# Moving the first expert group's sum, norm, squares and row transposes within the last bodies of a delta-rule attention and expert kernel

**Trace summary.** One profiled execution on the slowest core, in us unless ns is written; L12 is line 12 of the kernel. 1 busy time (PEld: TensorE's weight loads), 2 busy tenths in 40 slices (PEclk: granted clock), 3 DMA queues, 4 the chain that ended last, 5 costly groups with the idle time before them and its releaser, 6 DMA issues.

```text
span 2242.5 us, 49906 instructions
## 1 busy us (share of the span) xinstructions
PE 2184.5 (97%) x17998; PEld 1732.0 (77%) x17998; DVE 1771.3 (79%) x3235; ACT 1236.9 (55%) x3933; POOL 1172.5 (52%) x1194
## 2 busy tenths in 40 slices
PE   6899999999999999999999999999999999989998
PEld 3688888878888888888878888788888788876665
DVE  5788888888888888888878888888888888874665
ACT  4556565556656566656566665566656566542110
POOL 3455656555655556655556565556565556541000
PEclk8999999999999999999999999999999999999999
DMA  3453443434444444434343434344344443331100
GB/s 131 91 106 84 109 90 81 109 80 109 92 99 91 105 81 109 91 80 113 86 101 90 107 83 107 82 110 91 86 104 88 100 93 90 81 85 55 29 10 19
DMA packets 437604, 198.92 MB, mean 89 GB/s; under 512 B 409840, under 2 KB 415344, under 8 KB 437104
## 3 DMA queue, kind: packets, MB, share of 16 engines
q1 hardware_dynamic: 437360, 195.73, 38.8%
HBM read 92.39 MB, written 2.62 MB: 42 GB/s over the span
## 4 chain that ended last, share of the span: by engine, by line
PE 91%; DMA 4%; ACT 2%; DVE 2%; issue 1%; POOLq 0%; POOL 0%; DVEq 0%; SPq 0%; ACTq 0%
PE bank L996 18%; PE bank L1141 9%; PE bank L1023 9%; PE bank L552 5%; PE bank L1096 5%; PE bank L1123 5%; PE bank L1038 4%; DMA XT<-X 4%; PE bank L1057 4%; PE bank L1122 4%; PE bank L1047 4%; PE bank L1084 4%; PE bank L1106 4%; PE bank L1014 3%; PE bank L1131 3%; PE bank L1006 3%
## 5 line engine op out<-in xcount | busy, mean ns | idle before, releaser
L1300 DVE SCALAR_TENSOR_TENSOR conv<-bank,cw_all,conv 128x511 f32<-128x511 f32 (+2 forms) x768 | 565.1, 743 | 86.2 <-ACT conv L1189 76.8
L996 PE MATMUL bank<-xT,w_kh 128*128 128x512 f32 x1024 | 519.2, 599 | 0.4 <-ACT sqj L1212 0.4
L1240 ACT ACTIVATE X<-bank 128x512 f16<-128x512 f32 x384 | 230.3, 600 | 277.9 <-PE bank L1057 272.9
L1189 ACT ACTIVATE conv<-bank,cw_all 128x512 f32<-128x512 f32 x256 | 178.7, 698 | 243.4 <-PE bank L996 243.3
L925 POOL TENSOR_SCALAR_AFFINE_SELECT mhiT<-m32T 128x512 f16<-128x512 f32 x128 | 81.5, 637 | 385.5 <-DVE m32T L1312 385.5
L1331 DVE TENSOR_TENSOR N<-bank,lev 128x512 f16<-128x512 f32 x320 | 218.3, 682 | 76.2 <-PE bank L1047 76.1
L1141 PE MATMUL bank<-wo,ogT 128*128 128x256 f32 x1024 | 263.7, 380 | 0.7 <-ACT ogT L1258 0.7
L1023 PE MATMUL bank<-w_kh,xT 128*128 128x256 f32 x1024 | 242.7, 380 | 0.0
L1023 PEld LDWEIGHTS bank<-w_kh,xT 128*128 128x128 f32 x1024 | 185.7, 190 | 54.5 <-issue 30.1
L1141 PEld LDWEIGHTS bank<-wo,ogT 128*128 128x128 f32 x1024 | 185.1, 191 | 47.6 <-issue 30.1
L996 PEld LDWEIGHTS bank<-xT,w_kh 128*128 128x128 f32 x1024 | 165.1, 191 | 37.2 <-issue 32.1
(11 more groups left out here) (180 smaller groups left out, 5276.7 us busy)
## 6 DMA issues: line engine op xcount, KB each, us to landing
egb<-rows SPq DMA_DIRECT2D x64, 512.0 KB, 4.2
ecb<-rows SPq DMA_DIRECT2D x64, 512.0 KB, 4.0
w_kh<-w_heads SPq DMA_DIRECT2D x16, 768.0 KB, 4.7
XT<-X SPq DMA_TRANSPOSE x384, 3.0
wo_raw<-w_out SPq DMA_DIRECT2D x16, 256.0 KB, 4.8
xT<-x_cols SPq DMA_DIRECT2D x4, 512.0 KB, 7.0
xT<-gate_up SPq DMA_DIRECT2D x1, 2048.0 KB, 8.1
ecb<-x_rows SPq DMA_DIRECT2D x3, 512.0 KB, 4.0
```

The costliest lines, as they stand in the source:

```text
L996: mm = pe.matmul(PB[j % 2][:, :], w[:, k, g * P:(g + 1) * P], xT[:, k, b * SEQ:(b + 1) * SEQ], start=(k == 0), stop=(k == KT - 1))
L1189: act.activation(conv[:, g, :], PB[i % 2][:, :], ACT.Copy, scale=cw_all[:, head, g * TAPS + 3:g * TAPS + 4]).then_inc(s_tap, 1)
L1240: act.activation(blocks(X[:, p], i, 0), packed(IB[p], i), ACT.Copy).then_inc(s_x[p], 1)
L1300: dve.scalar_tensor_tensor(conv[:, g, m:], PB[j % 2][:, 0:SEQ - m], cw_all[:, head, g * TAPS + 3 - m:g * TAPS + 4 - m], conv[:, g, m:], op ...
```

**Starting point.**

| what | value |
|---|---|
| time, median of 3 | 2244.41 us (2240.54 to 2244.59) |
| the profiled execution | 2244.24 us, its span 2242.5 us |
| TensorE (PE) busy | 2184.5 us, 97% of the span |
| VectorE (DVE) busy | 1771.3 us, 79% |
| ScalarE (ACT) busy | 1236.9 us, 55% |
| GpSimd (POOL) busy | 1172.5 us, 52% |
| chain that ended last | PE 91%, DMA 4%, ACT 2%, DVE 2%, issue 1% |

**Task.**

```python
# x: (4, 512, 256)
def attn(x, ...):                        # 16 key heads, 32 value heads, DK = DV = 128
    mixed = silu(causal_conv(x @ w_qkv, conv_w))      # 4 taps
    q, k, v = split(mixed); q, k = l2norm(q), l2norm(k)
    beta = sigmoid(x @ w_b); g = -exp(A_log) * softplus(x @ w_a + dt_bias)
    def step(state, q_t, k_t, v_t, g_t, b_t):         # over the 512 positions
        state = state * exp(g_t)
        delta = (v_t - k_t @ state) * b_t
        state = state + outer(k_t, delta)
        return state, q_t @ state
    o = scan(step)
    o = o * silu(x @ w_z); o = o * rsqrt(mean(o * o) + eps) * norm_gamma
    return o @ w_out

def ffn(x, ...):                         # 8 routed experts, 2 chosen, and a shared one
    h = rmsnorm(x) * rms_weight
    top2 = top_k(softmax(h @ router_w)); w = top2 / sum(top2)
    return sum_e w[e] * (silu(h @ w_gate[e]) * (h @ w_up[e])) @ w_down[e] + shared(h)

x = layernorm(x + attn(x))
x = layernorm(x + ffn(x))
```

**Change tried.** Six of the places at which the steps of group 0's preparation are set move. BODIES - 2 is body 62 and BODIES - 1 is body 63; all the new and old places lie in one round, k = 61, in which VectorE works on bodies 61, 62 and 63 and no body is left for the convolution.

| step, engine | after, before the change | after, with the change |
|---|---|---|
| 0, VectorE | s 1 of body 62 | rhs 1 of body 62 |
| 2, VectorE | s 2 of body 62 | rhs 2 of body 62 |
| 3, ScalarE | u 3 of body 62 | u 2 of body 62 |
| 4, VectorE | og 1 of body 62 | rhs 3 of body 62 |
| 6, VectorE | res 1 of body 63 | og 0 of body 62 |
| 7, TensorE | finish 1 of body 63 | newton 1 of body 63 |

The order of VectorE in that round is: tt 1, join 1, p 0, s 0, join 2, p 1, rhs 1, acc 0, s 1, join 3, rhs 2, join 4, s 2, rhs 3, acc 1, og 0, og 1, res 0, res 1, tt 0. No instruction is added or removed, and GpSimd's orders are as before.

```diff
             def drain(name, i, n):                          # TensorE
-                if (name, i, n) == ("finish", 1, BODIES - 1):
+                if (name, i, n) == ("newton", 1, BODIES - 1):
                     prepare_tensor(pe, 7, 0)
...
             def drain(name, i, n):                          # ScalarE
-                if (name, i, n) == ("u", 3, BODIES - 2):
+                if (name, i, n) == ("u", 2, BODIES - 2):
                     prepare_scalar(act, 3, 0)
...
             def drain(name, i, n):                          # VectorE
-                if (name, i, n) == ("s", 1, BODIES - 2):
+                if (name, i, n) == ("rhs", 1, BODIES - 2):
                     prepare_vector(dve, 0, 0)
-                elif (name, i, n) == ("s", 2, BODIES - 2):
+                elif (name, i, n) == ("rhs", 2, BODIES - 2):
                     prepare_vector(dve, 2, 0)
-                elif (name, i, n) == ("og", 1, BODIES - 2):
+                elif (name, i, n) == ("rhs", 3, BODIES - 2):
                     prepare_vector(dve, 4, 0)
-                elif (name, i, n) == ("res", 1, BODIES - 1):
+                elif (name, i, n) == ("og", 0, BODIES - 2):
                     prepare_vector(dve, 6, 0)
```

**Estimate beforehand.** TensorE bounds the end from 2027 us; before, a chain of join, mask, growx, copy and DMA transpose. Terms 2.5, 0.6 and 0.6 gave 3.7 us, plus up to 2 for the clock, capped near 4; forecast 2240.8 us, range 2237.5 to 2244.0.

**After the run.** The edit hardly moved the run time (-0.22%).

| | before | with the change |
|---|---|---|
| time, median of 8 | 2242.97 us (2240.54 to 2245.72) | 2236.39 us (2233.36 to 2240.49) |
| ratio | | 0.9978, 95% interval 0.9969 to 0.9986 |
| span of the profiled execution | 2242.5 us | 2231.6 us |
| TensorE busy | 2184.5 us | 2180.1 us |

The kernel is faster by 0.22% (0.14% to 0.31%), which is 4.9 us (3.1 to 7.0) of 2243. The two medians stand 6.6 us apart, inside that interval; the times alone do not tell a gain of 3.6 us from one of 6. The two spans differ by more, 10.9 us. Of that 5.0 us lie ahead of the second growx of body 63 (1992.87 us before, 1987.85 us after), where the two kernels do the same work: it is the difference of one execution from another. Behind the first product of the expert part the spans agree to 0.1 us (215.1 and 215.2 us).

A forecast was written before the change was run, and what follows sets the result against it.

The forecast's parts named there:

- the wait for the mask goes: Ahead of the third growx: TensorE's 2.95 us wait for VectorE's mask ends, as the mask goes about 2.8 us earlier.
- the DMA transpose of the level before: Next limit on the third growx: 4.16 us after a copy ending at 1993.9, so growx starts some 2.5 us earlier.
- the rest of the round is transposes and copies: After the third growx: the rest of the round keeps the gain of some 2.5 us.
- the squares and the normalising stay in gaps: At their new places, normalising (1.4 us) and squares (1.7 us) were expected to stay in gaps.
- the row transposes are worth 0.6 us: Eight row transposes, 1.72 us, move into the wait for the last DMA transpose; about 0.6 us won.
- 0.6 us more by the earlier copies: Copies of the row transposes' result no longer hold up the first U: about 0.6 us more.
- The cap by the expert weights: Weight loads start after the last transpose, only 2.6 us earlier; the first expert matmul can't gain more than about 4 us.
- up to 2 us for the clock: Added to the 3.7 us if stretches at TensorE's lower clock (mean 0.60 in 2024 to 2026) shrink.
- Slower, with the squares and the normalising holding back the mask and the copy: Normalising delays the next mask, squares delay ScalarE's copy, both on the chain: 2247 us; chance of slower 0.06.

**Why the prediction was right in direction and too small in size.**

The main cause of the gain: VectorE did the first expert group's sum and statistics (3.1 us with the small steps) just when TensorE needed VectorE's mask for the doubling of the inverse. Moved into VectorE's idle time one step earlier, it holds up nothing. With this move alone the kernel took 2236.8 us beside 2243.3 (ratio 0.9971, 0.9961 to 0.9981). With all the other moves but not this one it took 2242.3 us (ratio 0.9995, 0.9987 to 1.0004). The whole change is at 0.9978 (0.9969 to 0.9986), or 4.9 us.

The forecast was 2240.8 us (3.6 us less), in a range from 2237.5 to 2244.0, and held a gain of more than 0.2% for less likely (0.36) than one within 0.2% (0.58). The ratio makes 2239.5 us of the 2244.4 that the forecast started from, inside the range; the median with the change, 2236.4 us, lies 1.1 us below it. The gain, 0.22%, stands at the edge of the two classes. That 3.6 us is too small rests on the trace (5.98 us) and on the kernel with the first sum alone moved, whose interval, 4.3 to 8.7 us, leaves it out; the interval of the change itself, 3.1 to 7.0 us, does not.

In what follows growx is the product of the doubling of the inverse that waits for VectorE's mask and for the DMA transpose of the level before; body 63 has six, and times count from its second.

Point by point:

- **That the wait for the mask goes, and the third growx comes 2.5 us earlier: right, with another limit.** It comes 3.04 us earlier (4.72 us for 7.76). The prediction had the DMA transpose of the level before as the next limit, at 4.16 us behind its copy. It was not: growx started 3.69 us behind that copy and waited for no transpose. Ahead of it stands a product (read) that waits 0.62 us for VectorE's state update, and growx followed without a gap; its mask, the next step on VectorE, ended at 1992.51, 0.06 us before it started. So the limit was again VectorE's order of steps.
- **That the rest of the round is transposes and copies and only keeps this gain: wrong, and the step that failed.** From the third growx to the first load of the expert weights the time fell by 1.28 us more, 13.27 to 11.99. Most of it is TensorE's clock. Before, behind the idle 2.95 us, the granted clock was 0.50 (1.2 GHz) from 2002 to 2004 us, while TensorE was busy all the time and its products stood on the chain; after, it was 1.00 there. The kernel before with three products that nobody reads put into that wait, and two into a later one, kept its mask where it was (7.77 us), had 1.00 throughout, and took 12.34 us for this piece. So at least 0.93 of the 1.28 us are the clock. Three other kernels with the clock at 1.00 behind this growx and the squares, scalings and row transposes in their old places took 12.33 to 12.35 us for it. The Trainium skill describes the like in "TensorE: Matmul & The Clock Gate", section "HAM oscillation — how this bites in real kernels": a wait for a DMA between two groups of products lets the array fall back to the lower clock, and the next group starts slow. The traces agree, here for a wait on VectorE: 0.50 behind the wait of 2.95 us, and 1.00 with the wait filled.
- **That the squares and the normalising stay in gaps at their new places: right.** From the fourth growx to the first load the change took 7.45 us, and the kernels with the squares in their old place 7.44 or 7.45, so the place of the squares cost and won nothing that a trace shows. The normalising put the next mask off (it started 0.85 us behind the start of the product that it masks, and 0.45 us with the first sum alone moved), but the growx behind that mask came no later. It came earlier: the other 0.35 us of the 1.28 lie between the third and the fourth growx, 4.54 us with the change and 4.89 to 4.91 in the four kernels at 1.00 with the other steps in their old places. There it waited 0.20 us for a DMA transpose that landed 3.7 us after its issue; with the change the same transpose took 3.0 us and nothing waited for it. Which of the moved steps brings this, or whether any does, is not shown; in the kernel before the transpose had taken 3.1 us, so that the 0.35 us may be the clock's as well.
- **That the row transposes are worth 0.6 us, and 0.6 us more by the earlier copies: not shown.** With them alone put back the ratio was 0.9962 (0.9948 to 0.9977), no slower than the change. Whatever they give ends at the wait for the weights.
- **The cap by the expert weights: right in kind, wrong in size.** The prediction had it at about 4 us. It let the loads start 2.6 us earlier; they started 4.3 us earlier (21.03 to 16.71 us behind the second growx), since the clock's part came on top. TensorE had also come to the first expert product 1.7 us behind the weights before, with the lower clock in the rows of 2014 to 2020 and of 2022 to 2026 us; with the two waits filled, at 1.00 throughout and the row transposes where they were, it waited 1.01 us for the weights instead. Together that is 6.0 us, which is what the trace shows. The cap itself binds: with the first sum moved and TensorE kept at the upper clock by two more unread products, it waited 1.00 us for the weights and came no sooner (29.01 us from the second growx, for 28.87 with the sum alone).
- **The sum.** Its terms gave 3.7 us, with up to 2 us for the clock set beside it and not in it. The stretch from the second growx to the first expert product shrank by 5.98 us: 3.04 the wait, about 0.9 the clock behind it, about 0.35 between the third and the fourth growx, 1.66 the later clock up to the cap. The terms that were too small are those of the clock: 2.6 us, of which the trace of the kernel before shows the sign, a granted clock of 0.50 from 2002 to 2004 us and of 0.55 and 0.60 from 2022 to 2026 us.
- **Slower, with the squares and the normalising holding back the mask and the copy:** this did not happen. The nearest to it was the change with the first sum put back, 0.7 us longer in the trace and equal in time.

What stays open: when the clock falls in the last part. With the row transposes in the same old place one execution had one stretch at the lower clock and another two, which is 1.7 us up to the expert product; and behind the same wait of 2.95 us the lower clock lasted about 3.4 us in the kernel before and about 10 us in the change with the first sum put back. One profile for each does not tell whether the order or the moment decides. Open too is why the transpose ahead of the fourth growx took 3.0 or 3.1 us in four kernels and 3.7 us in the other four.

**What to carry to other kernels.**

Work that has no hurry belongs in the idle time ahead of a short chain, not at the point where the chain needs the engine: look in the timeline for the idle time just before, not only for a place where the inputs are ready. When TensorE waits some us on a chain and the products behind the wait are on the chain too, price the wait twice: its own length, and what the granted clock of the rows behind it takes (here 2.9 and 0.9 us, and 1.7 us later on). Then look for the next transfer that a gain runs into, and count its start from what really releases it, at the new times.

**What the runs showed of the hardware.**

- A wait of TensorE of the same 2.95 us came with very different times at the lower clock: by an estimate from the mean clock of the rows, 3.4 us in the kernel before (0.93, 0.50 and 0.72 from 2000 to 2006 us) and 10 us in the change with the first sum put back (0.81, four rows of 0.50 and 0.63 from 1996 to 2008 us).
- The clock can be held by products whose result nobody reads: with three and two of them in the two waits every row from 1990 to 2030 us has 1.00, and the mean clock of all executions is 0.9945 for 0.9923. In time it was worth 0.08%, no more than the measurement is uncertain (0.9983 to 1.0001).
- An f32 product of 512 columns by 128 is two instructions and took 0.86 us at the upper clock, one line of the timeline being 2.74 us for three.
- The same DMA transpose, of 128 by 1024 elements in f16, took 3.9 to 4.6 us in the chains of six executions, with no relation to the edits, and later ones of the same size 3.0 to 3.7 us.
